# All adapter products first, then both wd stages in 512 columns, with x split on GpSimd

### What does this kernel compute?

```python
y  = einsum('bsi,boi->bso', x, w0[adapter_ids])          # stage A, one adapter for each batch
x  = x + einsum('bsi,oi->bso', y, wd * block_scale) + bias0   # stage F ("wd")
ax = einsum('bsi,bir->bsr', x, lora_A[labels])           # stage L
c  = einsum('bsi,oi->bso', x, w1) + bias1 + 0.5 * ax @ lora_B.T   # stage C
coeffs = softmax(mean_over_tokens(c) @ Wq.T @ keys.T / sqrt(128))
h  = einsum('bsi,eir->bser', c, lora_down)               # stage D
out = x + c @ W_org.T + einsum('be,bser,ero->bso', coeffs, h, lora_up)   # stages G and U
```

### Which lines change?

`DIRECT` goes from 3 to 4, and wd is loaded after all adapters instead of among them. TensorE computes all eight adapter products first and then the two wd stages, each in whole 512-column tiles. The y of the second half has a pair of buffers of its own, and the banks are reassigned. GpSimd makes both parts of x for adapters 4 to 7; its loads of the label weights come after that. The orders of ScalarE and VectorE are rewritten.

```diff
-    DIRECT = 3
+    DIRECT = 4
...
-    stream = chunks_of(*(("w0", b) for b in range(DIRECT - 1)))
-    for c in range(CHUNKS):
-        stream += [("w0", DIRECT - 1, c), ("wd", 0, c)]
-    stream += chunks_of(*(("w0", b) for b in range(DIRECT, B - 1)), ("w1", 0), ("w0", B - 1))
+    stream = chunks_of(*(("w0", b) for b in range(B)), ("wd", 0), ("w1", 0))
     stream += chunks_of(("worg", 0), ("down", 0), ("up", 0))
...
-    banks_of = {("F", 0): [5, 6, 7, 4], ("C", 0): [5, 6, 7, 5], ("F", 1): [6, 7, 5, 6],
-                ("C", 1): [7, 5, 6, 7], ("D", 0): [5, 6, 7, MISC], ("D", 1): [5, 6, 7, 5]}
+    banks_of = {("F", 0): [5, 6, 7, 4], ("F", 1): [5, 6, 7, 4], ("C", 0): [5, 6, 7, 5],
+                ("C", 1): [6, 7, 5, 6], ("D", 0): [7, 5, 6, MISC], ("D", 1): [7, 5, 6, 7]}
...
-        c_of, h_of = [c_pair, y_pair], [x1_pair, c_pair]
+        y_of = c_of = [y_pair, c_pair]
+        h_of = [x1_pair, y_pair]
...
-            pool.wait_ge(y_copied, DIRECT)
+            for b in range(DIRECT, B):
+                pool.wait_ge(x_in[b], 16)
+                if b >= DIRECT + 2:
+                    pool.wait_ge(a_done, CHUNKS * (b - 1))
+                hi, lo = x_pair[b % 2]
+                nc.gpsimd.tensor_copy(hi[:, :, :], x1[:, b, :, :]).then_inc(x_hi, 1)
+                pool.wait_ge(x_hi, b - DIRECT + 1)
+                nc.gpsimd.tensor_tensor(lo[:, :, :], x1[:, b, :, :], f32(hi[:, :, :]), ALU.subtract).then_inc(x_lo, 1)
```

ScalarE's new order after `copy_y(1)`:

```diff
+            split_y(1)
+            copy_y(2)
+            split_weight("w0", 4, 0)
+            split_y(2)
+            copy_y(3)
+            split_weight("w0", 4, 1)
+            split_weight("w0", 5, 0)
+            split_y(3)
+            split_weight("w0", 5, 1)
+            copy_y(4)
+            split_weight("w0", 6, 0)
+            split_y(4)
+            split_weight("w0", 6, 1)
+            copy_y(5)
+            split_weight("w0", 7, 0)
+            split_weight("w0", 7, 1)
+            split_y(5)
+            copy_y(6)
             split_wd(0)
             split_wd(1)
+            split_y(6)
             split_wd(2)
             split_wd(3)
             split_weight("w1", 0, 0)
+            copy_y(7)
+            split_weight("w1", 0, 1)
+            split_y(7)
```

TensorE's wd stages and order:

```diff
+            def stage_f0(meanwhile):
+
+                pe.wait_ge(y_lo, HB)
                 for c in range(CHUNKS):
                     pe.wait_ge(wd_lo, CK * (c + 1))
                     for m in range(KT):
+                        for k in range(c * CK, (c + 1) * CK):
+                            last = three_passes(bank[group_bank[group_no["F", 0, m]]][:, :], weight_tile("wd", k, m),
+                                                acts_tile(y_of[0], k), k == 0, k == KT - 1)
+                        if c == CHUNKS - 1:
+                            last.then_inc(group_done, 1)
+                        elif m == 0:
+                            meanwhile()
+
+            def stage_f1():
+                pe.wait_ge(y_lo, B)
                 for m in range(KT):
+                    dense(group_no["F", 1, m], "wd", m, y_of[1]).then_inc(group_done, 1)
...
-            stage_f0_first(lambda: turn_y(DIRECT - 1))
-            stage_a(DIRECT, 0)
-            stage_a(DIRECT, 1)
-            stage_a_and_turn(HB)
-            stage_f0_second(lambda: turn_y(HB))
-            stage_a(HB + 1, 0)
-            stage_a(HB + 1, 1)
-            for b in range(HB + 2, B - 1):
+            for b in range(DIRECT, B):
                 stage_a_and_turn(b)
+            stage_f0(lambda: turn_y(B - 1))
+            stage_f1()
             stage_l(0)
-            stage_c(0, lambda: turn_y(B - 2))
-            stage_a(B - 1, 0)
-            stage_a(B - 1, 1)
-            stage_f1(lambda: turn_y(B - 1))
+            stage_c(0)
             stage_g(0)
```

More of the change, by code:

```diff
@@ L68, in adaln_ffn_program @@
     W0_SLOTS = 4
-    DIRECT = 3
+    DIRECT = 4
     def chunks_of(*weights):
         return [(*w, c) for w in weights for c in range(CHUNKS)]
-    stream = chunks_of(*(("w0", b) for b in range(DIRECT - 1)))
-    for c in range(CHUNKS):
-        stream += [("w0", DIRECT - 1, c), ("wd", 0, c)]
-    stream += chunks_of(*(("w0", b) for b in range(DIRECT, B - 1)), ("w1", 0), ("w0", B - 1))
+    stream = chunks_of(*(("w0", b) for b in range(B)), ("wd", 0), ("w1", 0))
     stream += chunks_of(("worg", 0), ("down", 0), ("up", 0))
     chunk_no = {key: n for n, key in enumerate(stream)}
-    assert DIRECT * CHUNKS + CHUNKS == STAGES
     def is_direct(key):
@@ L307, in _ @@
             act.dma_start(bias1_sb[:, :], bias1).then_inc(small_in["bias1"], 16)
[L309 to L313, removed]
             def split_weight(kind, b, c):
@@ L345, in split_y @@
                 act.wait_ge(y_turned, b + 1)
-                if b >= HB:
-                    act.wait_ge(group_done, group_no["F", 0, KT - 1] + 1)
                 at = (b % HB) * S
-                nc.scalar.activation(y_pair[0][:, :, at:at + S],
+                nc.scalar.activation(y_of[b // HB][0][:, :, at:at + S],
                                      t_bank[:, :].rearrange("p (k s) -> p k s", k=KT), ACT.Copy)\
@@ L417, in _ @@
+            split_y(5)
+            copy_y(6)
             split_wd(0)
             split_wd(1)
-            split_y(1)
-            copy_y(2)
+            split_y(6)
             split_wd(2)
             split_wd(3)
[L423 to L438, removed]
             split_weight("w1", 0, 0)
-            split_x1(0, 0)
-            split_y(4)
-            split_x1(0, 1)
+            copy_y(7)
+            split_weight("w1", 0, 1)
+            split_y(7)
+            split_lora_b()
             split_lora_a(0)
-            split_x1(0, 2)
-            copy_y(5)
@@ L446, in _ @@
[L446 to L450, removed]
-            split_ax(0)
[L452 to L457, removed]
+            for c in range(CHUNKS):
+                split_weight("worg", 0, c)
+            for m in range(KT):
+                split_x1(0, m)
+            for c in range(CHUNKS):
+                split_weight("down", 0, c)
@@ L458, in _ @@
+            split_ax(0)
+            for m in range(KT):
                 split_c(0, m)
             split_lora_a(1)
[L460 to L463, removed]
             for m in range(KT):
                 split_x1(1, m)
-            for c in range(CHUNKS):
-                split_weight("down", 0, c)
             for c in range(CHUNKS):
@@ L482, in low @@
                 return nc.vector.tensor_tensor(out_lo, value, f32(hi), ALU.subtract)
[L484 to L487, removed]
             def scale_wd(k):
@@ L519, in split_y @@
                 at = (b % HB) * S
-                low(y_pair[1][:, :, at:at + S], t_bank[:, :].rearrange("p (k s) -> p k s", k=KT),
-                    y_pair[0][:, :, at:at + S]).then_inc(y_lo, 1)
+                hi, lo = y_of[b // HB]
+                low(lo[:, :, at:at + S], t_bank[:, :].rearrange("p (k s) -> p k s", k=KT),
+                    hi[:, :, at:at + S]).then_inc(y_lo, 1)
             def add_x(h, m):
@@ L619, in _ @@
             split_wd(1)
-            split_y(1)
             scale_wd(2)
             scale_wd(3)
+            split_y(6)
             split_wd(2)
             split_wd(3)
[L625 to L648, removed]
             split_weight("w1", 0, 0)
             split_weight("w1", 0, 1)
-            split_y(5)
+            split_y(7)
             split_lora_b()
-            split_ax(0)
[L654 to L659, removed]
+            split_lora_a(0)
+            add_x(0, 0)
+            split_weight("worg", 0, 0)
+            add_x(0, 1)
+            split_weight("worg", 0, 1)
+            add_x(0, 2)
+            split_x1(0, 0)
+            add_x(0, 3)
+            for m in range(1, KT):
+                split_x1(0, m)
+            for c in range(CHUNKS):
+                split_weight("down", 0, c)
+            for m in range(KT):
+                add_x(1, m)
+            split_ax(0)
+            for m in range(KT):
                 split_c(0, m)
             split_lora_a(1)
-            split_weight("worg", 0, 0)
-            split_y(7)
-            split_weight("worg", 0, 1)
             for m in range(KT):
-                add_x(1, m)
                 split_x1(1, m)
-            for c in range(CHUNKS):
-                split_weight("down", 0, c)
             for c in range(CHUNKS):
@@ L772, in stage_f0_first @@
                     for m in range(KT):
[L773 to L778, removed]
-                for m in range(KT):
[L780 to L795, removed]
+                        for k in range(c * CK, (c + 1) * CK):
[7 more added lines that the diff above has]
+                pe.wait_ge(y_lo, B)
+                for m in range(KT):
+                    dense(group_no["F", 1, m], "wd", m, y_of[1]).then_inc(group_done, 1)
             def stage_l(h):
@@ L810, in stage_l, with stage_c @@
                 last.then_inc(ax_done, 1)
-            def stage_c(h, meanwhile=None):
+            def stage_c(h):
```

(4 more changed lines are left out.)

### Where does the old version spend its time?

The page is one execution under the profiler, slowest core; times in us unless marked ns, Lnnn a source line. Parts: engine busy times, 40 slices in busy tenths (PEclk is TensorE's granted clock), DMA queues, the critical chain, the costliest instruction groups (busy, mean ns, idle before and its releaser), DMA issues.

```text
span 157.6 us, 2104 instructions
## 1 busy us (share of the span) xinstructions
PE 151.4 (96%) x780; PEld 125.9 (80%) x780; DVE 77.0 (49%) x137; ACT 58.3 (37%) x111; POOL 8.5 (5%) x24
## 2 busy tenths in 40 slices
PE   6689999999999999999999999999999999999992
PEld 6535499889898888998889788778888888889892
DVE  0001799589997975756850364427344413000221
ACT  3002598496879526422901612036443200000000
POOL 2000002162240000000000000000000000000000
PEclk9999999999999999999999999999999999999999
DMA  2899999999977000000000000000000042200224
GB/s 70 271 330 421 408 403 405 397 399 308 402 221 244 0 0 0 4 0 0 0 0 0 4 0 0 0 0 0 4 0 0 0 125 75 67 4 0 67 67 133
DMA packets 10074, 19.03 MB, mean 121 GB/s; under 512 B 1360, under 2 KB 5456, under 8 KB 10064
## 3 DMA queue, kind: packets, MB, share of 16 engines
q1 hardware_dynamic: 8992, 17.57, 31.1%
q0 software_dynamic: 496, 1.05, 2.2%
q10 hardware_dynamic: 576, 0.27, 0.6%
HBM read 16.79 MB, written 2.10 MB: 120 GB/s over the span
## 4 chain that ended last, share of the span: by engine, by line
PE 91%; DMA 4%; SPq 2%; issue 1%; DVE 0%
PE bank L691 27%; PE bank L692 26%; PE bank L693 26%; PE bank L719 5%; DMA staged<-w 4%; PE bank L807 2%; PE bank L737 2%; PE bank L823 1%; SPq L254 1%; SPq L249 1%; PE bank L862 1%; PE bank L875 0%; DVE x L611 0%; SPq L262 0%; SPq L244 0%
## 5 line engine op out<-in xcount | busy, mean ns | idle before, releaser
L611 DVE TENSOR_TENSOR x<-bank,x 128x512 f32<-128x512 f32 (+1 forms) x9 | 5.7, 632 | 25.4 <-PE bank L693 25.4
L691 PE MATMUL bank<-y_hi,wd_hi 128*128 128x256 f32 (+1 forms) x60 | 17.8, 297 | 0.0
L692 PE MATMUL bank<-y_lo,wd_hi 128*128 128x256 f32 (+1 forms) x60 | 17.4, 290 | 0.0
L693 PE MATMUL bank<-y_hi,wd_lo 128*128 128x256 f32 (+1 forms) x60 | 17.4, 289 | 0.0
L719 PE MATMUL bank<-staged,x 128*128 128x512 f32 x24 | 11.1, 598 | 2.1 <-DMA staged<-w 2.1
L482 DVE TENSOR_TENSOR y_lo<-bank,y_hi 128x512 fp32r<-128x512 f32 x8 | 5.5, 684 | 14.5 <-ACT y_hi L349 14.5
L692 PE MATMUL bank<-x1s_lo,w_hi 128*128 128x512 f32 x32 | 12.5, 390 | 0.0
L691 PE MATMUL bank<-x1s_hi,w_hi 128*128 128x512 f32 x32 | 12.5, 390 | 0.0
L691 PEld LDWEIGHTS bank<-y_hi,wd_hi 128*128 128x128 f32 x60 | 11.4, 190 | 1.3 <-DVE y_lo L482 1.1
L693 PE MATMUL bank<-x1s_hi,w_lo 128*128 128x512 f32 x32 | 12.5, 389 | 0.0
L693 PEld LDWEIGHTS bank<-y_hi,wd_lo 128*128 128x128 f32 x60 | 11.4, 191 | 0.2
(11 more groups left out here) (116 smaller groups left out, 351.0 us busy)
## 6 DMA issues: line engine op xcount, KB each, us to landing
staged<-w SPq DMA_DIRECT2D x18, 512.0 KB, 9.1
x<-xT SPq DMA_DIRECT2D x7, 256.0 KB, 7.8
out<-x SPq DMA_DIRECT2D x7, 256.0 KB, 2.6
staged<-wd SPq DMA_DIRECT2D x2, 512.0 KB, 9.6
staged<-worg SPq DMA_DIRECT2D x2, 512.0 KB, 8.1
staged<-down SPq DMA_DIRECT2D x2, 512.0 KB, 7.8
staged<-up SPq DMA_DIRECT2D x2, 512.0 KB, 4.2
lora_a_sb<-lora_a POOLq DMA_DIRECT2D x8, 64.0 KB, 5.2
```

The source lines that it names most:

```text
L611: nc.vector.tensor_tensor(x1_tile, by_batch(bank[at][:, :])[:, b0:b1, :], x1_tile, ALU.add)\
L691: nc.tensor.matmul(acc, s_hi, m_hi, start=first, stop=False)
L692: nc.tensor.matmul(acc, s_hi, m_lo, start=False, stop=False)
L693: return nc.tensor.matmul(acc, s_lo, m_hi, start=False, stop=last)
```

### What were the times without the change?

| | |
|---|---|
| time, median of 3 runs (lowest to highest) | 158.88 us (158.69 to 161.77) |
| the profiled execution: its own time, its span | 159.25 us, 157.6 us |
| busy: PE, PEld, DVE, ACT, POOL | 151.4, 125.9, 77.0, 58.3, 8.5 us |
| chain that ended last, share of PE | 91% |
| granted TensorE clock, mean | 0.998 |
| 18 to 42 us of the span: DVE busy, ACT busy | 21.4, 18.7 of 24 us |
| loads in that stretch | 404 GB/s, then 368 GB/s |
| one turn of y on the chain (L737 x4) | 0.44 us |
| y copied out, high part of y (ACT) | 597, 588 ns |
| low part of y (DVE) | 684 ns |
| c split: high part (ACT L395), low part (DVE L560) | 690, 745 to 750 ns |

### What was expected?

TensorE was taken to bound the kernel, 91% of the last chain. Waits of 1.9 + 1 + 2 + 1.5, less 0.3, gave about 6 us, called 5 for overlap: 164 us, range 160 to 167.

### Did it help?

The edit cost 5.4% of the run time.

| | before | after |
|---|---|---|
| time, median | 159.32 us (158.69 to 161.77, 4 runs) | 167.93 us (167.13 to 168.09, 4 runs) |
| ratio, 95% interval | | 1.0544 (1.0481 to 1.0607) |
| the profiled execution: its time, its span | 159.25 us, 157.6 us | 168.02 us, 166.4 us |
| busy PE, DVE, ACT, POOL | 151.4, 77.0, 58.3, 8.5 us | 154.1, 73.0, 53.8, 20.1 us |
| chain that ended last, share of PE | 91% | 75% |

What follows compares the result with a forecast made beforehand.

Steps and rivals of the forecast that it cites:

- TensorE's own work would stay about the same: Wide tiles save about 0.8 us, the fourth direct adapter costs 3.6 against 2.8; TensorE's work stays within 0.3 us.
- A wait of 1.2 us inside adapter 4: ScalarE's order puts copy_y(3) ahead of adapter 4's second half, so TensorE waits about 1.2 us there.
- 0.7 us of waits in the later adapters: Split adapters follow each other with no slack on ScalarE and VectorE; TensorE waits 0.7 us after adapter 4's wait.
- 1 us ahead of wd: VectorE runs without a gap into wd's scalings and low parts, 5.5 us; about 1 us of waiting before that stage.
- 2 us at the last turn: The last turn waits 2 us, because its copy_y(7) stands behind the wd splits and one w1 chunk.
- 1.5 us ahead of worg: worg's stage follows w1's directly and waits for the last c split, 0.69 + 0.75, about 1.5 us.
- the 1 us taken off: Waits summed to about 6 us; as some may overlap, the forecast said 5.

### Why was the prediction right in direction and too small?

The main cause of the slower time is that TensorE waits for hand-offs that in the old sequence had other stages' work ahead of them. Between the first turn and worg's stage the same work took 59.36 us with no gap before and 67.40 us with 8.51 us of gaps after; less the gaps it is 58.89. Four of the gaps, 5.56 us, are gone when four places in the orders and waits are changed and all else of the change is kept: the stretch then takes 62.56 us, and the kernel 162.11 us instead of 167.93, of which about 1 us is an earlier first turn. That this work covered them is shown by a run for worg's hand-off: with the old sequence put back, the orders of splits rewritten to suit it and worg's wait left as it was, the gap of 1.77 us did not come. For the other hand-offs it is read from the traces before and after.

- That TensorE's own work would stay about the same: right. Less the gaps, the stretch is 0.5 us shorter; the forecast had taken 0.3 off for it, though its rows came out even. A wide pass steps by 0.23 us where a narrow one steps by 0.12, so the page's means, 390 ns against two of 285, promise a gain that is not there: those durations overlap.
- A wait of 1.2 us inside adapter 4, because ScalarE copies y 3 ahead of splitting that adapter's second half: right, 1.16 us idle, a gap of 1.32. With the split put ahead of the copy it does not come.
- 0.7 us of waits in the later adapters: 1.03 + 0.50 + 0.28 = 1.81 us. This is the first term that was too small, and GpSimd is why: its part in the change was priced as free work. Its low part of x took 1.27 us alone and 2.33 beside VectorE, adapter 6 waited for it, and two weight splits of VectorE grew from 2.44 to 3.85 us. With x back on the other engines alone, the 1.03 became 0.49, the 0.50 went, and the term measured 0.77.
- 1 us ahead of wd and 2 us at the last turn, behind copy_y(7): 0.74 and 1.76, right.
- 1.5 us ahead of worg, which now follows w1 directly: 1.77, right. Letting the first tile wait block by block removed it whole.
- Not in the sum at all: 0.71 us ahead of the second wd stage in the first trace. GpSimd starts the label loads only after its last x split, and the split of those weights stands ahead of the first wd result in VectorE's order: the last lora_b load landed at 52.2 us, and VectorE was held up until then. The second trace of the same kernel does not have this gap; there VectorE had that split done 1.9 us earlier.
- Also not in the sum: a first turn 0.56 us later. In adapter 0's products the weight loads took 0.34 us instead of 0.19; in a second trace of the same kernel the granted clock reads 0.50 there. Why is left open.

By the first trace the whole is 1.32 + 1.81 + 0.74 + 1.76 + 1.77 + 0.71 + 0.40 (a slow first split pass of adapter 4) - 0.47 of work + 0.56 ahead of the first turn = 8.6 us. The forecast had summed to about 6 us, and 1 us was then taken off because some waits might overlap, so 5 us was forecast; on TensorE's timeline each wait stands by itself. The step that failed is this sum. Its term for the later adapters, 0.7 us, measured 1.81, since GpSimd's x splits had no price; 0.71 us for GpSimd's late label loads and 0.56 us ahead of the first turn were put at nothing; and the 1 us taken off had no row behind it.

How much is GpSimd and how much the orders has no single answer. From the first turn to worg's stage, x back alone won 1.60 us, the orders alone 4.84, both 5.67: with the orders mended, x on GpSimd costs 0.8 us, and the second trace of the changed kernel, without the gap at the label loads, is only 0.74 us longer there than with x back. With both edits the kernel took 161.34 us against 158.84 for the kernel before, measured beside it. These 2.5 us are in the main gaps of 2.2 us, mostly waits for VectorE's chain of weight splits, while adapters follow each other with nothing in between.

### What carries over to other kernels?

Before gathering like stages, look at what the scattered ones covered: a stage that needs no new operands is the time in which other engines prepare the next one. Price each hand-off that becomes direct (copy, transpose, split, last block of a stage) and add these up in full, and place each item in an engine's fixed order by when its consumer needs it. Work moved to an idle engine has a price where it shares memory access with the engine it relieves, and delays whatever stands behind it in that engine's queue.

### What was not expected of the hardware?

- In the trace after, GpSimd and VectorE slowed each other only where VectorE read two SBUF operands: at the worst a VectorE weight split went from 1.22 to 2.30 us, and GpSimd's subtract from 1.27 to 2.33 and its cast from 0.61 to 1.61. Splits reading a PSUM bank kept 0.68 us.
- A load of label weights on GpSimd's queue is some 0.54 us of work, but ahead of each of the last seven, where the label is fetched as its address, the timeline after shows 1.8 to 3.2 us of "issue": the eight loads start from 37.9 to 59.7 us.
- About 3 us of slow products right after the first wait for weights brought the first turn at 14.3 to 14.5 us in three traces, against 13.25 to 13.82 us in the four without them. The wait ahead was 1.4 to 2.1 us where they came and 1.0 to 1.75 us where they did not. Two of the three show the granted clock at 0.50 there, the lower level of 1.2 GHz. The third, the first trace of the changed kernel, reads 1.00; its weight loads of 0.34 us and steps of 0.85 us match those of the other two (0.33 to 0.34, and 0.85).
